# Pair moments on two row tiles of TensorE, with W loaded behind the first blocks of x

## What was changed

The 128 rows of the array are used as two tiles of 64 rows. Each tile takes two batch rows of a group, so `x_diag` has 2 x 27 columns and not 4 x 27; the two tiles write to two different banks, and each bank takes eight groups. The number of fills and their size in PSUM stay. A step waits for two free banks where it waited for one. W1 and W2 are loaded through SyncE's queue after x of block 1, the diagonal of block 1 through ScalarE's; the products of block 1 come before the split of `w_raw` on VectorE, and ScalarE's casts of W2 stand between the evictions of block 1 and no longer of block 0. Seven matmuls of zeros remain of nine.

```diff
+ROW_TILES = 2
+TB = BL // ROW_TILES
+TILE_ROWS = K * TB
-WIDTH = BL * MC
-PER_BANK = 4
-NB_BANK = PER_BANK * BL
-FILLS = 2 * GB // PER_BANK
+WIDTH = TB * MC
+PER_BANK = 16 // TB
+NB_BANK = PER_BANK * TB
+STEPS = GB // PER_BANK
+FILLS = 2 * STEPS * ROW_TILES
...
-WARM = 9
+WARM = 7
...
-        x_diag = [sb(f"x_diag{slot}", [128, BL, GB, MC]) for slot in range(2)]
+        x_diag = [sb(f"x_diag{slot}", [128, TB, GB, MC]) for slot in range(2)]
...
+        def load_diag(queue, t, g0, g1, loaded):
+            for bl in range(BL):
+                rows = slice(K * bl, K * (bl + 1))
+                queue.dma_start(x_diag[t % 2][rows, bl % TB, g0:g1, :].rearrange("p g m -> p (g m)"),
+                                x_cols[rows, (t * GB + g0) * MC:(t * GB + g1) * MC]).then_inc(loaded, 16)
...
             load_x(1, 0, 16, x_loaded[1])
-            sp.wait_ge(diag_zeroed, 2)
-            load_diag(1, 0, 16, diag_loaded[1])
+
+            sp.dma_start(w_raw[:, :, :], w_pairs.rearrange("p (r c) -> p r c", c=DW)).then_inc(w_loaded, 16)
+            for part, (j0, j1) in enumerate(W2_LOADS):
+                sp.dma_start(w2_raw[:, j0:j1, :], w2_t[:, j0 * H:j1 * H].rearrange("p (r c) -> p r c", c=H)
+                             ).then_inc(w2_loaded[part], 16)
             load_x(2, 0, 16, x_loaded[2])
...
+            dve.wait_ge(x_loaded[1], 16)
+            for g0, g1 in PIECES:
+                products(1, g0, g1)
             dve.wait_ge(w_loaded, 16)
...
-            dve.wait_ge(x_loaded[1], 16)
-            for g0, g1 in PIECES:
-                products(1, g0, g1)
...
-            def fill(n, slot, q, half):
+            def fill(t, n, step, half):
+
                 columns = slice(LL, PAIRS) if half else slice(0, LOW_ROWS)
-                rows = HIGH_ROWS if half else LOW_ROWS
-                for g in range(PER_BANK):
-                    last = nc.tensor.matmul(bank(n)[0:rows, g * WIDTH:(g + 1) * WIDTH],
-                                            prods[slot][:, q * PER_BANK + g, columns],
-                                            x_diag[slot][:, :, q * PER_BANK + g, :], start=True, stop=True)
-                last.then_inc(filled, 1)
+                out_rows = HIGH_ROWS if half else LOW_ROWS
+                for i in range(PER_BANK):
+                    g = step * PER_BANK + i
+                    if half:
+                        for k, (g0, g1) in enumerate(pieces_of(t)):
+                            if g0 == g:
+                                pe.wait_ge(prods_ready, pieces_before(t) + k + 1)
+                    for r in range(ROW_TILES):
+                        rows = slice(TILE_ROWS * r, TILE_ROWS * (r + 1))
+                        last = nc.tensor.matmul(bank(n + r)[0:out_rows, i * WIDTH:(i + 1) * WIDTH],
+                                                prods[t % 2][rows, g, columns], x_diag[t % 2][rows, :, g, :],
+                                                start=True, stop=True)
+                        if i == PER_BANK - 1:
+                            last.then_inc(filled, 1)
...
                     for k in range(2):
-                        n = BLOCK_FILL[t] + 2 * q + k
-                        if n >= BANKS:
-                            pe.wait_ge(kept, n - BANKS + 1)
-                        if TURN_FILL <= n - BANKS < TURN_FILL + TURNS:
-                            pe.wait_ge(coef_lo_ready, n - BANKS - TURN_FILL + 1)
-                        fill(n, t % 2, q, 1 - k)
+                        n = BLOCK_FILL[t] + (2 * step + k) * ROW_TILES
+                        end = n + ROW_TILES - 1
+                        if end >= BANKS:
+                            pe.wait_ge(kept, end - BANKS + 1)
+                        for bank_before in range(n - BANKS, end - BANKS + 1):
+                            if TURN_FILL <= bank_before < TURN_FILL + TURNS:
+                                pe.wait_ge(coef_lo_ready, bank_before - TURN_FILL + 1)
+                        fill(t, n, step, 1 - k)
...
             act.wait_ge(ones_set, 2)
             nc.scalar.activation(warm[:, :], prods[1][:, 0, LL + CONST:LL + CONST + 1], ACT.Copy)
-            act.dma_start(w_raw[:, :, :], w_pairs.rearrange("p (r c) -> p r c", c=DW)).then_inc(w_loaded, 16)
-            for part, (j0, j1) in enumerate(W2_LOADS):
-                act.dma_start(w2_raw[:, j0:j1, :], w2_t[:, j0 * H:j1 * H].rearrange("p (r c) -> p r c", c=H)
-                              ).then_inc(w2_loaded[part], 16)
+            act.wait_ge(diag_zeroed, 2)
+            load_diag(act, 1, 0, GB, diag_loaded[1])
...
             for f in range(FILLS):
                 keep(0, f)
+            for f in range(FILLS):
+                keep(1, f)
                 if f < len(W2_PARTS):
                     j0, j1 = W2_PARTS[f]
                     act.wait_ge(w2_loaded[j1 > W2_LOADS[0][1]], 16)
                     nc.scalar.activation(w2_hi[:, j0:j1, :], w2_raw[:, j0:j1, :], ACT.Copy
                                          ).then_inc(w2_hi_ready, 1)
-            for f in range(FILLS):
-                keep(1, f)
```

More of the change, by code:

```diff
@@ L284, in load_x @@
                              x_ext[:, (t * GB + g0) * XW:(t * GB + g1) * XW]).then_inc(loaded, 16)
[L286 to L290, removed]
             load_x(0, 0, 8, x_loaded[BLOCKS])
@@ L294, in _ @@
             sp.wait_ge(diag_zeroed, 1)
-            load_diag(0, 8, 16, diag_loaded[0])
+            load_diag(sp, 0, 8, 16, diag_loaded[0])
             load_x(1, 0, 16, x_loaded[1])
-            sp.wait_ge(diag_zeroed, 2)
-            load_diag(1, 0, 16, diag_loaded[1])
+            sp.dma_start(w_raw[:, :, :], w_pairs.rearrange("p (r c) -> p r c", c=DW)).then_inc(w_loaded, 16)
+            for part, (j0, j1) in enumerate(W2_LOADS):
+                sp.dma_start(w2_raw[:, j0:j1, :], w2_t[:, j0 * H:j1 * H].rearrange("p (r c) -> p r c", c=H)
+                             ).then_inc(w2_loaded[part], 16)
             load_x(2, 0, 16, x_loaded[2])
@@ L304, in _ @@
                 sp.wait_ge(filled, BLOCK_FILL[t - 2] + FILLS)
-                load_diag(t, 0, GB, diag_loaded[t])
+                load_diag(sp, t, 0, GB, diag_loaded[t])
                 if t + 1 < BLOCKS:
@@ L495, in _ @@
             pe.wait_ge(ones_set, 2)
             def moments_of(t):
[L498 to L502, removed]
+                for step in range(STEPS):
+                    if t == 0 and step == 0:
                         pe.wait_ge(diag_loaded[BLOCKS], 16)
-                    if q == (0 if t else 2):
+                    if step == (0 if t else 1):
@@ L580, in _ @@
             act.dma_start(x_diag[0][:, :, 0:8, :].rearrange("p b g m -> p b (g m)"),
-                          diag_first.rearrange("p (b r) -> p b r", b=BL)).then_inc(diag_loaded[BLOCKS], 16)
+                          diag_first.rearrange("p (b r) -> p b r", b=TB)).then_inc(diag_loaded[BLOCKS], 16)
             act.wait_ge(ones_set, 2)
             nc.scalar.activation(warm[:, :], prods[1][:, 0, LL + CONST:LL + CONST + 1], ACT.Copy)
-            act.dma_start(w_raw[:, :, :], w_pairs.rearrange("p (r c) -> p r c", c=DW)).then_inc(w_loaded, 16)
-            for part, (j0, j1) in enumerate(W2_LOADS):
-                act.dma_start(w2_raw[:, j0:j1, :], w2_t[:, j0 * H:j1 * H].rearrange("p (r c) -> p r c", c=H)
-                              ).then_inc(w2_loaded[part], 16)
+            act.wait_ge(diag_zeroed, 2)
+            load_diag(act, 1, 0, GB, diag_loaded[1])
             def keep(t, f):
                 n = BLOCK_FILL[t] + f
-                half, q = 1 - f % 2, f // 2
+                step, half, r = f // (2 * ROW_TILES), 1 - f // ROW_TILES % 2, f % ROW_TILES
                 rows = HIGH_ROWS if half else LOW_ROWS
-                b0 = (t % 4) * (GB * BL) + q * NB_BANK
+                b0 = (t % 4) * (GB * BL) + (step * ROW_TILES + r) * NB_BANK
                 act.wait_ge(filled, n + 1)
@@ L695 @@
     x_cols = np.ones((BL, K, GROUPS, MC), np.float32)
-    x_cols[..., :M] = x.reshape(GROUPS, BL, M, K).transpose(1, 3, 0, 2)
+    grouped = x.reshape(GROUPS // PER_BANK, ROW_TILES, PER_BANK, TB, M, K)
+    x_cols[..., :M] = grouped.transpose(1, 3, 5, 0, 2, 4).reshape(BL, K, GROUPS, M)
     x_ext = x_cols[..., X_FIELDS + [HALF + f for f in X_FIELDS]]
-    diag_first = np.zeros((BL, K, BL, 8, MC), np.float32)
+    diag_first = np.zeros((BL, K, TB, 8, MC), np.float32)
     for bl in range(BL):
-        diag_first[bl, :, bl] = x_cols[bl, :, 0:8]
+        diag_first[bl, :, bl % TB] = x_cols[bl, :, 0:8]
     rows = pair_fields()
```

## What the kernel has to compute

```python
def _cin_layer(x_prev, x0, W, b):
    return jnp.einsum('bik,bjk,hij->bhk', x_prev, x0, W) + b[None, :, None]
x1 = _cin_layer(inputs, inputs, W1, b1)     # inputs (512, 26, 32) float32
x2 = _cin_layer(x1, inputs, W2, b2)         # W1 (128, 26, 26), W2 (128, 128, 26)
return jnp.sum(jnp.concatenate([x1, x2], axis=1), axis=-1)   # (512, 256)
```

## Where the time went without the edit

| | |
|---|---|
| median of 3 runs | 107.25 us (105.55 to 107.94) |
| profiled execution, its time | 105.22 us |
| its span | 103.4 us |
| granted TensorE clock | 1.0 |
| PE busy, share of the span | 95.7 us, 92% |
| DVE busy | 75.7 us, 73% |
| ACT busy | 72.9 us, 70% |
| POOL busy | 28.3 us, 27% |

### Its profile

One profiled execution on the slowest core, in us unless ns is written; L12 is line 12 of the kernel. 1 busy time (PEld: TensorE's weight loads), 2 busy tenths in 40 slices (PEclk: granted clock), 3 DMA queues, 4 the chain that ended last, 5 costly groups with the idle time before them and its releaser, 6 DMA issues.

```text
span 103.4 us, 2231 instructions
## 1 busy us (share of the span) xinstructions
PE 95.7 (92%) x844; PEld 94.2 (91%) x844; DVE 75.7 (73%) x199; ACT 72.9 (70%) x137; POOL 28.3 (27%) x72
## 2 busy tenths in 40 slices
PE   5997949999999999969699999999999999999990
PEld 5996849999999999969699999999999999999980
DVE  0893299999910999999999999800677968997400
ACT  4126897699999667658676676767988769885211
POOL 7100000110000999719996000000049800000000
PEclk9999999999999999999999999999999999999999
DMA  3999974025000001509898852200009587300011
GB/s 66 307 396 401 317 222 114 0 67 136 0 3 6 0 0 54 153 15 193 107 177 192 143 133 63 55 6 0 0 0 187 79 152 170 99 0 0 0 51 51
DMA packets 6170, 10.64 MB, mean 103 GB/s; under 512 B 1652, under 2 KB 4374, under 8 KB 6062
## 3 DMA queue, kind: packets, MB, share of 16 engines
q1 hardware_dynamic: 4144, 6.33, 25.4%
q0 software_dynamic: 1056, 1.67, 8.9%
q10 hardware_dynamic: 960, 2.51, 6.5%
HBM read 6.98 MB, written 0.52 MB: 73 GB/s over the span
## 4 chain that ended last, share of the span: by engine, by line
PE 55%; DVE 18%; ACT 13%; DMA 8%; SPq 3%; issue 1%
PE ps L490 30%; ACT d L611 12%; DMA x_ring<-x_ext 8%; PE ps L564 7%; PE ps L565 7%; PE ps L563 7%; DVE s L227 5%; DVE s L241 3%; PE ps L550 3%; DVE s L235 2%; DVE prods L394 2%; SPq L289 2%; DVE prods L386 2%; DVE s L225 1%; DVE prods L388 1%
## 5 line engine op out<-in xcount | busy, mean ns | idle before, releaser
L490 PEld LDWEIGHTS ps<-x_diag,prods 128*92 128x92 f32 (+1 forms) x512 | 49.1, 164 | 4.1 <-DVE prods L394 2.9
L490 PE MATMUL ps<-x_diag,prods 128*92 128x108 f32 (+1 forms) x512 | 49.8, 257 | 3.3 <-DVE prods L394 1.7
L595 ACT ACTIVATE moments<-ps 105x432 f32<-105x432 f32 x64 | 33.4, 528 | 15.7 <-PE ps L490 15.5
L476 DVE TENSOR_TENSOR value_lo<-moments,value_hi 126x768 fp32r<-126x768 f32 (+3 forms) x20 | 16.2, 848 | 8.2 <-ACT value_hi L636 7.8
L563 PE MATMUL ps<-value_hi,coef_hi 126*128 126x256 f32 (+3 forms) x64 | 18.5, 289 | 0.0
L564 PE MATMUL ps<-value_lo,coef_hi 126*128 126x256 f32 (+3 forms) x64 | 18.1, 283 | 0.0
L636 ACT ACTIVATE value_hi<-moments 126x768 fp32r<-126x768 f32 (+3 forms) x20 | 14.5, 757 | 1.5 <-PE ps L565 1.2
L386 DVE TENSOR_TENSOR prods<-x_ring 128x448 f32<-128x448 f32 (+1 forms) x17 | 10.0, 589 | 5.6 <-DMA x_ring<-x_ext 5.6
L394 DVE TENSOR_TENSOR prods<-x_ring 128x672 f32<-128x672 f32 (+1 forms) x17 | 13.7, 807 | 0.0
L611 ACT ACTIVATE d<-ps 128x352 f32<-128x352 f32 x26 | 12.1, 465 | 0.4
L564 PEld LDWEIGHTS ps<-value_lo,coef_hi 126*128 126x128 f32 (+3 forms) x64 | 12.3, 192 | 0.1
(11 more groups left out here) (62 smaller groups left out, 105.5 us busy)
## 6 DMA issues: line engine op xcount, KB each, us to landing
x_ring<-x_ext SPq DMA_DIRECT2D x7, 288.0 KB, 3.5
x_diag<-x_cols SPq DMA_DIRECT2D x28, 54.0 KB, 2.1
w_raw<-w_t ACTq DMA_DIRECT2D x1, 896.0 KB, 9.5
w_raw<-w_t ACTq DMA_DIRECT2D x1, 768.0 KB, 6.7
out_t<-res SPq DMA_DIRECT2D x4, 128.0 KB, 1.7
x_diag<-diag_first ACTq DMA_DIRECT2D x1, 432.0 KB, 4.5
u_raw<-w_t SPq DMA_DIRECT2D x1, 384.0 KB, 7.6
moments<-moments POOLq DMA_DIRECT2D x1, 364.0 KB, 7.5
```

The source lines that it names most:

```text
L476: nc.vector.tensor_tensor(value_lo[v % RING][0:rows, 0:n, :], values(c, u0, u1), value_hi[v % RING][0:rows, 0:n, :].bitcast(F32), ALU.subtract
L490: last = nc.tensor.matmul(bank(n)[0:rows, g * WIDTH:(g + 1) * WIDTH], prods[slot][:, q * PER_BANK + g, columns], x_diag[slot][:, :, q * PE ...
L595: nc.scalar.activation(moments[t // 4][0:rows, MC * half:MC * (half + 1), b0:b0 + NB_BANK], bank(n)[0:rows, 0:PER_BANK * WIDTH].rearrange( ...
```

## Expected

Weight loads were to bound PE in blocks 4 to 7 (net 2.4 us gained), ScalarE the start (3.0), VectorE the unchanged middle: 5.4 us off 107.25, forecast 101.8 us, range 96.5 to 105.5.

## On the chip

Change in run time: +5.0%.

The changed kernel takes 111.38 us (median of 4 runs, 109.88 to 111.86) against 106.4 us of the kernel before in the same set: a ratio of 1.050 with an interval of 1.044 to 1.056, slower by 5%. The profiled execution has a span of 109.7 us, where it was 103.4 us.

A forecast was written before the change was run, and what follows sets the result against it.

The forecast's parts named there:

- Two zero matmuls fewer let PE begin up to 0.9 us earlier: At the start, with fewer zeros ahead of block 0: PE begins up to 0.9 us earlier, within the start's 3.0 us.
- Weight loads of the two tiles run at once: Blocks 4 to 7: parallel loads bound PE at 84 ns against 96, taking 21.5 us, 3.0 less; taken as likely.
- The strongest way to slower: Tile loads take turns, 168 ns a pair, 10.8 us a block, near 130 us; slower by over 2% given 0.15.
- x of block 1 ahead of W; 3.0 us gained at the start: Blocks 0 and 1: earlier x leaves ScalarE the limit, its last eviction near 18.3 us instead of 21.28; 3.0 us gained.
- The middle keeps its length: Between the start and blocks 4 to 7: no change in length, since VectorE sets it.
- 0.6 us more for the second bank: Before blocks 4 to 7: the first fill needs two banks split instead of one, giving 0.6 us back, net 2.4 gained.

## Review

### Why the prediction was wrong

The changed kernel was forecast at 101.8 us, 5% faster, and measured 111.38, 5% slower (ratio 1.050, 1.044 to 1.056), outside the range of 96.5 to 105.5 us.

**The main cause is the two matmuls of zeros that were taken away, ahead of a stream on row tiles that cannot make up for them.** Seven zeros end at 4.4 us, mostly before TensorE goes from 1.2 to 2.4 GHz; the moments on two row tiles then begin at the lower level and do not bring the higher one. The first record of the granted clock is a rise at 29.68 us, under the full-array W2 stage, where with nine zeros it stands at 4.94 us. The 256 records of blocks 0 and 1 take 21.4 us, 83 ns each, instead of 11.3 us, 44 ns each, and the W2 stage behind them also runs slow for its first 3.6 us. With nine zeros put back and nothing else altered, the kernel took 100.73 us, 4.7% faster than the kernel before (ratio 0.953, 0.946 to 0.960); with twelve it took 101.17 us.

Point by point:

- *"Two zero matmuls fewer let PE begin up to 0.9 us earlier."* This is the step that failed. PE did begin 0.75 us earlier (4.63 us for 5.38), but the zeros were priced by their own length alone, not by the rate of what follows. On the full array the same removal cost nothing: the old kernel with seven zeros took 105.7 us, a ratio of 0.9998 (0.996 to 1.004). With the moments put back on the full array and the rest of the change kept, seven zeros included, the kernel took 103.28 us; in its traced execution, the longest of four at 104.50 us, the start was slow too, until 10 us, but the rate then rose under the moments themselves. The change took away two zeros and, with the same edit, the full-array stream that had made them dispensable. The moment of the rise moves. In the six traces of kernels with seven to twelve zeros in which it fell near them, its record stands between 3.90 and 5.73 us; in the old kernel itself it was 5.73 us, behind the end of nine zeros at 5.26 us. The Trainium skill, "TensorE: Matmul & The Clock Gate", section "What you observe", lets the moment vary by 500 ns either way from run to run; these six traces scatter wider, over 1.8 us.
- *Weight loads of the two tiles run at once, and bound PE at 84 ns for a pair, 21.5 us for blocks 4 to 7.* Borne out, with a size off. The stretch took 22.43 us for 512 records, 87.6 ns for two, against 24.51 us before: 2.1 us gained of the 3.0 forecast. The time follows the columns of the weights, while the moving side has 54 columns throughout: a pair of records takes 92.5 ns with 105 columns and 81.9 ns with 92 (1.48 and 1.31 us for 32 records). That is 0.82 ns for each column of the pair, the 0.85 ns by which one load grew in the old trace (170 and 159 ns), so two loads cost the time of one. The old kernel's pace did not follow its weights: a bank took 0.76 us with either. Its limit was therefore another than the loads, most likely its 108 moving columns, and this is why half the columns gained only 8.5% in the stretch. The Trainium skill, "TensorE: Matmul & The Clock Gate", section "LDWEIGHTS (loading the stationary operand)", has a load's time grow with its columns and not its rows, P / 1.2 ns, an estimate of 87.5 and 76.7 ns here, 5 ns under the two measured; "TensorEngine Tiling (Array Packing)", section "Key Properties", lets tiles load and multiply in parallel. The measured pairs agree with both, and loads of 64 rows showed 169 and 158 ns where those of 128 rows showed 170 and 159.
- *The strongest way to slower: the loads of the two tiles take turns, near 130 us.* It did not happen. It would have been 168 ns a pair, and the slow start shows nearly that pace, 83 ns a record, but the cause there was the clock: the same instructions ran at 44 ns with two more zeros ahead of them.
- *x of block 1 ahead of W; 3.0 us gained at the start.* PE no longer waited for x of block 1, as forecast, but ScalarE was not the limit behind it. It was to end its copies of block 1 at 18.3 us instead of 21.28; with nine zeros it ended them at 19.26 us, 2.0 us gained, and yet the folding on VectorE began 4.1 us earlier, at 29.67 us instead of 33.75. The W2 stage goes at PE's pace, 12.6 us in both kernels, and PE began it at 16.45 us instead of 20.5. ScalarE makes up for a late start there, 26 copies in 10.52 us instead of 12.46 (lines below). With full-array moments, the new order and seven zeros, 2.4% were gained (ratio 0.976, 0.967 to 0.985).
- *The middle keeps its length; 0.6 us more for the second bank.* The folding on VectorE did keep its length. But the tiles finish blocks 2 and 3 sooner, PE stands still for 1.6 to 1.8 us instead of 0.8, and the granted clock falls to 0.5 for the transposes, 5.35 us instead of 3.68. That was not foreseen, and it set the start of block 4, 0.9 us more behind in the changed kernel. The second bank showed only where zeros ahead of the transposes kept the clock up: block 4 then waited 1.32 us behind them instead of 0.79, 0.5 us more, close to the 0.6 forecast.

ScalarE's copies of the 26 banks of W2 in the old kernel and, behind them, in the kernel with nine zeros:

```profile
21.25 12.46 ACT L611 ACTIVATE d<-ps 128x352 f32<-128x352 f32 x26
...
19.12 10.52 ACT L625 ACTIVATE d<-ps 128x352 f32<-128x352 f32 x26
```

The sum of the forecast, 5.4 us, stands close to what the kernel gains once the clock is up: a span of 98.3 us with nine zeros against 103.4, 5.1 us. In part that is luck: the start gave 4 us for 3.0, the stream of blocks 4 to 7 gave 2.1 for 3.0, the middle lost 0.7 for 0.6, and the last part lost 0.2.

### What to carry to other kernels

Zeros ahead of the first real matmul are worth what the rate of the work behind them is worth: before you cut them, ask whether that work can bring the clock up by itself, and leave a margin, since the rise moves from run to run (nine zeros gave 100 us three times and 112 us once; twelve gave 101 us four times). When work goes onto row tiles, look at the waits of PE ahead of a tiled stretch (1.3 us was followed by a fall here), because a clock that fell there stayed down until full-array work came. Judge the level at the start by the pace of equal instructions, since the view can print 1.00 there without a record behind it.

### What the runs showed of the hardware that was not expected

- Row-tiled matmuls (64 rows, 54 columns, weights of 92 or 105 columns) hold 2.4 GHz but were not seen to regain it. Begun at the lower level they stayed there for 21.4 us at the start; and where PE had stood still for 1.3 us ahead of them, the clock fell under them and stayed at 0.50 for their other 40 us. Full-array work came out of it in 3.6 us (the W2 stage and the transposes), 4.4 us (the last part, behind those 40 us), and 3.1 and 4.7 us (the moments on the full array).
- A good gap filler made the kernel 20 us slower. Sixteen records of zeros ahead of the transposes kept the clock up for these, and moved the idle time behind them, where the tiled stream could not repair the fall: 121.37 us against 101.17.
- The granted clock has no record before its first change. A slow start is printed as 1.00 until the record of the rise, at 29.68 us in the changed kernel; the fall in mid-kernel reads 0.50.
- A stop is not always followed by a fall. The old kernel kept its clock through 0.8 us ahead of the transposes and 1.71 us ahead of block 1; with seven zeros a stop of 2.33 us at that place was followed by one.
- Why tiles do not raise the clock is open: the smaller matmuls, the two tiles themselves and the share of time spent on weights were not told apart. That the stop of 1.3 us is what made the clock fall under the tiles rests on one kernel: every other tiled stretch that held the clock had no such stop ahead of it.
